# Masks of reverse edges one block ahead, one-hots of the source lists two blocks ahead, in a fused graph network kernel

### What is the reference?

```python
def gcn_conv(x, W, b, src, dst, n):                  # layer 0: two of these, each with a ReLU
    xw = x @ W
    deg = jnp.ones((n,), x.dtype).at[dst].add(1.0)
    dinv = jax.lax.rsqrt(deg)
    norm = dinv[src] * dinv[dst]
    out = jax.ops.segment_sum(xw[src] * norm[:, None], dst, num_segments=n)
    return out + xw * (dinv * dinv)[:, None] + b

# layer 1: mean over both directions of the edges
msg_cat = jnp.concatenate([nodes[src] @ W1.T, nodes[dst] @ W2.T], axis=0)
idx = jnp.concatenate([dst, src], axis=0)
seg_sum = jax.ops.segment_sum(msg_cat, idx, num_segments=n)
seg_cnt = jax.ops.segment_sum(jnp.ones((idx.shape[0], 1)), idx, num_segments=n)
msg = jnp.where(seg_cnt > 0, seg_sum / jnp.maximum(seg_cnt, 1), 0.0)
return jax.nn.relu(nodes @ W0.T + msg)

# layer 2: three times  Z = (1 + eps) * X + segment_sum(X[src], dst);  X = relu(Z @ W1 + b1) @ W2 + b2
# layer 3: attention over the edges of each dst, with an embedding of the edge's type
```

### What was edited?

In the mean stage the masks of reverse edges are written one block ahead: in its turn n VectorE writes that of block n+1, where it wrote that of block n, and only in the first turn both. The ring of these masks keeps its two buffers. In the convolutions the one-hots are chosen two blocks ahead instead of one, from a ring of twelve tiles instead of six; half of the ring lies in the buffer that held the six, the other half in another buffer that is not in use in these stages. The number of masks and of one-hots stays as it was.

```diff
@@ -1760,7 +1760,7 @@
         w_put_y = sigs("w_put_y", DS)
         own_scale = raw
         w_clear = sig("w_clear")
-        MR, BR, STORE_LAG, OR, SR = 3, 2, 3, 6, 4
+        MR, BR, STORE_LAG, OR, SR = 3, 2, 3, 12, 4
         blocks_of = in_b
         got_rows = in_a[:, :, :, :].rearrange("p s g f -> p (s g f)")[:, 0:DS * 2 * WIN * P].rearrange(
             "p (s w f) -> p s w f", s=DS, w=2 * WIN)
@@ -1769,8 +1769,12 @@
         back_rows = (row_ids, same, from_last, norm)
         back_window = [t[:, :, :].rearrange("p e f -> p (e f)")[:, 0:2 * WIN * WC].rearrange("p (w c) -> p w c", w=2 * WIN)
                        for t in (msg, sums)]
-        which_w = row_ids[:, :, :].rearrange("p e f -> p (e f)").bitcast(bf16)[:, 0:OR * WINDOWS].rearrange(
-            "p (s w) -> p s w", s=OR)
+        which_parts = [t[:, :, :].rearrange("p e f -> p (e f)").bitcast(bf16)[:, 0:OR // 2 * WINDOWS].rearrange(
+            "p (s w) -> p s w", s=OR // 2) for t in (row_ids, norm)]
+
+        def which_w(t):
+            return which_parts[t % OR // (OR // 2)][:, t % (OR // 2), :]
+
         put_at = same[:, :, :].rearrange("p e f -> p (e f)").bitcast(bf16)[:, 0:SR * 3 * P].rearrange(
             "p (s z f) -> p s z f", s=SR, z=3)
         rank_junk = from_last[:, :, :].rearrange("p e f -> p (e f)")[:, 0:WINDOWS]
@@ -1991,18 +1995,18 @@
 
                         if t:
                             ranked.wait(pe, t - 1)
-                            nc.tensor.matmul(banks[4][:, 0:WINDOWS], rest_b[:, :], which_w[:, (t - 1) % OR, :],
+                            nc.tensor.matmul(banks[4][:, 0:WINDOWS], rest_b[:, :], which_w(t - 1),
                                              start=False, stop=False, skip_group_check=True)
                         if t < TILES:
                             chosen.wait(pe, t)
-                            nc.tensor.matmul(banks[4][:, 0:WINDOWS], upper_b[:, :], which_w[:, t % OR, :],
+                            nc.tensor.matmul(banks[4][:, 0:WINDOWS], upper_b[:, :], which_w(t),
                                              start=t == 0, stop=t == TILES - 1, skip_group_check=True)\
                                 .then_inc(ranking.of(t), 1)
                         if t:
                             chosen_at.wait(pe, t - 1)
                             for z in range(3):
                                 last = nc.tensor.matmul(banks[5 + z][:, 0:WINDOWS], put_at[:, (t - 1) % SR, z, :],
-                                                        which_w[:, (t - 1) % OR, :], start=t == 1, stop=t == TILES,
+                                                        which_w(t - 1), start=t == 1, stop=t == TILES,
                                                         skip_group_check=True)
                             last.then_inc(listed.of(t - 1), 1)
 
@@ -2154,13 +2158,13 @@
 
                     def choose(t):
                         listed.wait(dve, t - OR)
-                        v.tensor_scalar(which_w[:, t % OR, :], span_h[:, :], by_src[:, 0, t:t + 1], None, ALU.is_equal)\
+                        v.tensor_scalar(which_w(t), span_h[:, :], by_src[:, 0, t:t + 1], None, ALU.is_equal)\
                             .then_inc(chosen.of(t), 1)
 
                     def rank_tile(t):
                         ranking.wait(dve, t)
                         v.tensor_tensor_reduce(out=rank_junk, in0=banks[4][:, 0:WINDOWS],
-                                               in1=which_w[:, t % OR, :], scale=1.0, scalar=0.0, op0=ALU.mult, op1=ALU.add,
+                                               in1=which_w(t), scale=1.0, scalar=0.0, op0=ALU.mult, op1=ALU.add,
                                                accum_out=rank_of[:, t % SR, :]).then_inc(ranked.of(t), 1)
 
                     def place_tile(t):
@@ -2272,7 +2276,7 @@
                     v.memset(got_rows[:, :, :, :], 0.0).then_inc(w_clear.sem, 1)
                     build_masks(0)
                     build_masks(1)
-                    for t in tiles_of[0]:
+                    for t in tiles_of[0] + tiles_of[1]:
                         choose(t)
                     for s_, st in enumerate(stages):
                         lo, hi = STEPS * s_, STEPS * (s_ + 1)
@@ -2285,9 +2289,10 @@
                             steps = tiles_of[n] if n < hi else []
                             if st.mean and n < hi:
                                 if n == lo:
+                                    build_back_masks(n)
                                     weigh_own(n)
-                                build_back_masks(n)
                                 if n + 1 < hi:
+                                    build_back_masks(n + 1)
                                     weigh_own(n + 1)
                             if steps:
                                 list_tile(steps[0])
@@ -2305,7 +2310,7 @@
                                 residual(b)
                             if n < hi and n + 2 < total:
                                 build_masks(n + 2)
-                            for t in tiles_of[n + 1] if n < hi and n + 1 < total else []:
+                            for t in tiles_of[n + 2] if n < hi and n + 2 < total else []:
                                 choose(t)
                             if st.y_to is not None and lo <= b < hi:
                                 statistics(b)
```

### What does the profiler show before the change?

One profiled execution on the slowest core, in us unless ns is written; L12 is line 12 of the kernel. 1 busy time (PEld: TensorE's weight loads), 2 busy tenths in 40 slices (PEclk: granted clock), 3 DMA queues, 4 the chain that ended last, 5 costly groups with the idle time before them and its releaser, 6 DMA issues. The chain is left out here.

```text
span 4598.8 us, 80048 instructions
## 1 busy us (share of the span) xinstructions
PE 3066.9 (67%) x19061; PEld 2625.6 (57%) x19061; DVE 2749.0 (60%) x11248; ACT 1718.2 (37%) x4413; POOL 2867.9 (62%) x2726
## 2 busy tenths in 40 slices
PE   4401777766675666666668887887888666665554
PEld 1101666656664666666657776776777555554433
DVE  7876777769994443344323232222777677777778
ACT  0076333334443444444433332332566522222121
POOL 1001766467765777777447767776777577774554
PEclk9855888888887877887889999998999899995555
DMA  6076444358884444444435554454788655546778
GB/s 244 19 251 232 136 131 131 126 189 263 263 258 131 144 150 144 146 144 151 129 121 157 161 160 136 152 161 154 249 284 286 194 131 131 130 118 192 247 248 300
DMA packets 545378, 814.82 MB, mean 177 GB/s; under 512 B 87313, under 2 KB 218545, under 8 KB 543506
## 3 DMA queue, kind: packets, MB, share of 16 engines
q1 hardware_dynamic: 375858, 567.83, 37.8%
q0 software_dynamic: 85920, 127.53, 11.6%
q10 hardware_dynamic: 83264, 115.64, 6.9%
HBM read 523.54 MB, written 334.80 MB: 187 GB/s over the span
## 5 line engine op out<-in xcount | busy, mean ns | idle before, releaser
L1924 POOL DMA_INDIRECT t_in_a<-table_a,idx_w x882 | 949.2, 1076 | 547.2 <-issue 269.3
L1924 POOL DMA_INDIRECT t_in_a<-table_b,idx_w x882 | 956.3, 1084 | 434.5 <-issue 420.6
L2057 ACT ACTIVATE feat<-wide 128x512 f32<-128x512 f32 x490 | 290.5, 593 | 1158.9 <-PE wide L1949 1158.0
L1949 PE MATMUL wide<-t_in_c,t_in_a 128*128 128x172 f32 x2940 | 553.9, 327 | 212.6 <-DMA t_in_a<-table_b,idx_w 145.1
L2024 PEld LDWEIGHTS wide<-weights,feat 128*128 128x128 f32 x3920 | 562.2, 211 | 153.8 <-issue 144.6
L2215 DVE TENSOR_TENSOR t_node_y<-wide,bias 128x512 f32<-128x512 f32 x294 | 201.0, 684 | 681.9 <-PE wide L2024 681.8
L1949 PEld LDWEIGHTS wide<-t_in_c,t_in_a 128*128 128x128 f32 x2940 | 464.0, 202 | 233.9 <-DMA t_in_a<-table_b,idx_w 160.4
L2024 PE MATMUL wide<-weights,feat 128*128 128x128 f32 x3920 | 575.6, 295 | 2.9 <-DVE t_node_y L2215 2.0
L2093 ACT ACTIVATE t_node_h<-t_node_y,scale 128x128 f32<-128x128 f32 x1176 | 468.2, 485 | 134.0 <-DVE scale L2266 132.5
L2234 DVE TENSOR_TENSOR t_node_y<-t_node_y,t_in_x 128x1024 f32<-128x1024 f32 x98 | 120.7, 1231 | 555.5 <-ACT t_node_y L2073 553.5
L2143 DVE TENSOR_TENSOR t_in_c<-span_w,loc_w 128x1032 f32<-128x1032 f32 x294 | 360.2, 1226 | 54.8 <-PE wide L1949 54.8
(11 more groups left out here) (290 smaller groups left out, 6276.9 us busy)
## 6 DMA issues: line engine op xcount, KB each, us to landing
t_in_b<-table_a SPq DMA_DIRECT2D x147, 512.0 KB, 5.2
t_in_b<-table_b SPq DMA_DIRECT2D x147, 512.0 KB, 5.8
xs<-t_node_y SPq DMA_DIRECT2D x147, 512.0 KB
t_in_x<-xs SPq DMA_DIRECT2D x147, 512.0 KB
table_b<-t_node_h ACTq DMA_DIRECT2D x98, 512.0 KB
table_a<-t_node_h ACTq DMA_DIRECT2D x98, 512.0 KB
t_in_x<-in_x SPq DMA_DIRECT2D x194, 256.0 KB
table_a<-t_node_h SPq DMA_DIRECT2D x49, 512.0 KB
```

Source lines behind the costliest of these rows:

```text
L1924: pool.indirect_dma_start(out=got_rows[:, n % DS, h * WIN + j, :], out_offset=None, in_=st.table, in_offset=bass.IndirectOffsetOnAxis(ap=i ...
L1949: last = nc.tensor.matmul(by_g[:, :, p0:p0 + WP], got_rows[:, k, h * WIN + j, :], window[:, n % MR, h * WIN + j, :].rearrange("p (g q) -> ...
L2057: nc.scalar.activation(flat_half(q), sum_bank(q)[:, :], ACT.Copy).then_inc(flat.of(q), 1)
```

### What were the times without the change?

| | |
|---|---|
| Time, median of three runs | 4588.62 us (4587.18 to 4596.94) |
| Profiled execution: time / span | 4600.58 us / 4598.8 us |
| Mean granted TensorE clock | 0.837 |
| TensorE matmuls (PE), busy | 3066.9 us, 67% |
| VectorE (DVE), busy | 2749.0 us, 60% |
| GpSimd (POOL), busy | 2867.9 us, 62% |
| ScalarE (ACT), busy | 1718.2 us, 37% |

### What did the forecast say?

It took GpSimd's gathers to bound the mean stage once the mask is early, and VectorE to set the pace in the convolutions. Mean 45 + second convolution 27 + first 18 = 90 us, so 4499 us, between 4465 and 4545.

### What happened to the run time?

Run time went down by 2.9%.

The kernel takes 4456.06 us after the change (median; 4453.9 to 4463.07) against 4592.78 us for the kernel before on the same chip: a ratio of 0.9708, 95% interval 0.9695 to 0.9720, or 137 us less.

The account below looks back on a forecast made before the run.

Parts of the forecast that it names:

- The step that failed: First convolution: of VectorE's 108.8 us of waits for products, 1.54 us in about 47 blocks stays; of the other 36, 18 counted.
- counted 45 for safety: Mean stage: with the mask one block ahead it ends at about 2290, some 51 us earlier; 45 us counted.
- The forecast of 27 us: Second convolution: nearly all of VectorE's 33.3 us of waits for products should go; 27 us counted.
- The way to the other side: Mean stage: gathers beside VectorE take 1.98 us instead of 0.99, stage grows some 35 us, time about 4614; slower: 0.03.

### Why was the prediction right in its direction and too small in one stage?

**The main cause.** The kernel took 137 us less, mainly for two reasons. With the one-hots early TensorE no longer idles in the first convolution and keeps nearly its full clock (0.98 instead of 0.86), which alone is worth some 46 us there; and with the masks of reverse edges early the mean stage ends 33 us behind GpSimd's last gather instead of 84. The second convolution, too, ends 33 us behind its last gather, instead of 56. By stages of the profiled executions the change won 57.8 us in the first convolution, 56.3 us in the mean stage, and 23.8 us in the second convolution. The forecast was 18, 45 and 27 us, so 90. The second convolution came out as forecast within 3 us and the mean within 11; the first was mis-sized by 40 us, and that is nearly all of the miss of 43 us in the predicted time.

**The first convolution: most of the gain is TensorE's clock.** In the kernel before, TensorE idled about 1.8 us in each block for the first one-hot, and 38 of 48 blocks took 10.47 us on average, the other ten 9.20 us. Four neighbouring blocks of the kernel before (from, to, length; busy us of TensorE's matmuls and weight loads, VectorE, ScalarE, GpSimd; granted clock, DMA share, GB/s):

```profile
750.70:761.20 10.50, 8.34 (x51) 6.88 (x51) 7.67 (x28) 3.52 (x10) 6.28 (x7) 0.84 0.40 129
761.20:770.50 9.30, 6.83 (x51) 5.65 (x51) 7.59 (x29) 3.52 (x10) 6.59 (x7) 1.00 0.46 145
770.50:780.90 10.40, 8.29 (x51) 7.12 (x51) 7.48 (x29) 3.43 (x10) 6.05 (x7) 0.84 0.37 122
780.90:791.30 10.40, 8.29 (x51) 7.06 (x51) 7.48 (x29) 3.43 (x10) 6.05 (x7) 0.84 0.41 127
```

The work is the same, 51 matmuls each, but at a granted clock of 0.84 they took 8.3 us and at 1.00 they took 6.83. The timeline of the kernel before shows a slow block and then a fast one, the wait and the product that follows it:

```profile
701.04 0.42 PE L1998 MATMUL wide<-row_ids,upper_b 128*128 128x294 bf16 x1 [1.85 <-DVE row_ids L2157]
...
701.99 1.91 PE L2024 MATMUL wide<-weights,feat 128*128 128x128 f32 x8
...
704.01 1.13 DVE L2221 SCALAR_TENSOR_TENSOR t_node_y<-wide,dinv,bias 128x128 f32<-128x128 f32 x4 [1.07 <-PE wide L2024]
...
711.58 0.30 PE L1998 MATMUL wide<-row_ids,upper_b 128*128 128x294 bf16 x1 [1.88 <-DVE row_ids L2157]
...
712.09 1.05 PE L2024 MATMUL wide<-weights,feat 128*128 128x128 f32 x8
...
713.25 1.12 DVE L2221 SCALAR_TENSOR_TENSOR t_node_y<-wide,dinv,bias 128x128 f32<-128x128 f32 x4
```

The wait for the one-hot is as long in both (1.85 and 1.88 us). In the slow block the same eight matmuls (four products, two instructions each) then took 1.91 us instead of 1.05, and VectorE, which sets the pace there, waited 1.07 us for them; in the fast block it waited for nothing at this place. So the idle time did little harm by itself. It let the clock fall from the 2.4 GHz level to the 1.2 GHz level for a part of the block, and the slow products behind it did the harm. The proof is the kernel before with eight unused products put into that wait: the one-hots stayed late, TensorE had more to do, the clock rose from 0.86 to 0.99, VectorE's waits for products fell from 118.9 to 73.7 us, as low as after the change, and the stage fell from 514.2 to 467.7 us (the whole kernel took 4540.62 us instead of 4589.32). That is 46 us of the 57.8. The 11 us left, from 467.7 to 456.4, came with the early one-hots at the full clock; whether the eight unused products cost a part of them was not tried.

The Trainium skill, page "TensorE: Matmul & The Clock Gate", reports such a swing of another kernel, one that cycles through PSUM banks, in its section "A second HAM failure mode: psum-queue depth-cycling": short idle times between groups of matmuls, often enough, let the clock swing between its two levels. The trace agrees in the swing: 0.84 in 38 blocks of 48 and 1.00 in ten, with waits of some 1.8 us.

**The step that failed.** The prediction took VectorE's waits for products in this stage, 108.8 us, left out 1.54 us in each of 47 blocks as tied to writes that do not move, and counted half of the remaining 36 us. The part left out was right: after the change 73.8 us of such waits remain, 48 of them, none over 1.54 us. The rest was mis-sized, at 18 us where 45 went. It went wholly; the half was taken without a reason. And it was more than 36 us, as the waits were read from a stretch that holds 44 of the left-out waits, and 47 were charged against it. VectorE's waits for products over the whole stage, before and then after:

```profile
DVE t_node_y L2221 <- PE wide L2024: 118.9, 86, 2.0
```

```profile
DVE t_node_y L2225 <- PE wide L2028: 73.8, 48, 1.5
```

The prediction laid these waits to the late one-hots and did not look at the clock; it was the slow products behind the idle time that caused them, since they went with the one-hots still late. A block shrank from 10.20 to 9.01 us on average, which over 48 blocks is 57 us. The 12 us beyond these waits were put at nothing, as VectorE executes the same instructions; but it was busy for 363.25 us in the stage instead of 372.50, and why is not shown. What would have shown the main part was in the trace of before: blocks of the same work at 10.4 and at 9.2 us, with the granted clock as the only difference that comes before VectorE's wait.

**The mean stage: right, counted too low.** The prediction said that GpSimd, with its gathers, is next behind the mask of reverse edges, and that the stage would end some 33 us after the last gather. It ended 33.20 us after it, instead of 84.47; that is 51 us, the very number worked out. (In the three runs that left these masks late the gap was 80.6 to 81.9 us, so that 47 to 51 us is the fair figure.) I had then counted 45 for safety. Another 5 us came from the gathers: from the first gather's start to the last one's end the stage took 832 us instead of 837. With the masks of reverse edges moved alone the stage took 866.5 us and the convolutions stayed at 512.8 and 474.0. TensorE's 290 us of waits for that mask, which the view of before ends with `issue` only, turned into 264 us of waits for gathers in that run and 263 with the whole change; only what GpSimd's lead had grown to by the end could come back.

**The second convolution: the right size by luck, and the same mechanism as in the mean.** The forecast of 27 us came from VectorE's waits for products, and of their 33.3 us 3.0 are left, as forecast. But the gathers set the end here too: they took 418 us from the first one's start to the last one's end before and 417 us after, and what shrank is the gap behind the last one, from 55.5 to 33.3 us. With the one-hots moved alone the stage took 450.8 us, so it owes this to them. That these 22 us lie near the 27 counted from VectorE's waits is chance. TensorE now waits 125.8 us for gathers, where it waited 15.1 us before (the line of the kernel before follows), so I expect a still faster VectorE to bring little more in this stage.

```profile
PE wide L1949 <- DMA t_in_a<-table_b,idx_w: 15.1, 2, 11.0
```

**The way to the other side did not come.** The prediction's slower case was that gathers, once in step with VectorE's operations of 1.2 us, would take 1.98 us instead of 0.99 more often. It had four of them in each block, so 196 in the mean stage. Of the stage's 588 gathers 68 took over 1.5 us before and 67 after, and GpSimd was busy there for 653.24 us after and 658.28 us before. The Trainium skill, page "GPSIMD Engine Reference", section "1. Specifications", says that GpSimd shares its SBUF interfaces with VectorE, in contention with instructions in a 2-port performance mode or with two inputs from SBUF. The masks are of the second kind, and the trace agrees: after the change 91 of the stage's gathers took over 1.1 us, every one of them beside a TENSOR_TENSOR of VectorE (a mask or another sum or product of two tiles), and none of the 445 gathers without one beside them took over 1.01 us. No run here took the masks away.

**Left open.** How short or how rare the idle time must be for the clock to stay up was not tried. The stages that the change does not touch took 8 us less in the profiled execution after, 4 of them behind the second isomorphism step; the profiled execution before (4600.58 us) was itself above its median, and nothing in the code explains a difference there.

### What carries over to other kernels?

Before you price a wait of TensorE, compare iterations of the same work by their granted clock: a wait that costs little by itself can still cost the next engine a full microsecond through the slower matmuls behind it (here 1.07 us a block), and filling it with unused matmuls that end in time is a cheap test (here 46 us of 57.8). In a stage in which one engine runs ahead of the others, measure how far its lead has grown at the end, from its last instruction to the next stage's first: that, not the sum of the waits, is what speeding up the rest gives back (51 us of 290 here). And charge a recurring wait only against the iterations that the stretch really holds.

### What did the runs show of the hardware?

With an idle time of TensorE of about 1.8 us in each block of some 10 us, the granted clock was 0.84 in 38 blocks of 48 and 1.00 in ten, and eight matmul instructions (four products of 128x128 f32 tiles) behind it took 1.91 us in a slow block instead of 1.05. Sixteen unused matmul instructions of 1.95 us in that idle time kept the clock at 0.99 on average, and twenty-four, which outlasted the idle time, cost VectorE 0.64 us a block again.

In the mean stage a gather issued by GpSimd took 1.0 us, and up to 2.0 us when it began beside a VectorE instruction with two tile inputs: 91 of 97 such gathers took over 1.1 us after the change, and none of the 445 that had no such instruction beside them.
